# Writing out the engines' step loops of a four-layer graph network kernel

### What is the reference?

```python
def _L0_gnn_ref(...):            # attention over edges, 8 heads, then feed-forward
    scores = jnp.sum(q[src] * k[dst], axis=-1) / math.sqrt(D) + edge_bias
    mx = jax.ops.segment_max(scores, dst, num_segments=N)
    ex = jnp.exp(scores - mx[dst])
    den = jax.ops.segment_sum(ex, dst, num_segments=N)
    wv = v[src] * (ex / den[dst])[:, :, None]
    out = jax.ops.segment_sum(wv, dst, num_segments=N).reshape(N, HID) @ oW + ob
    x = layer_norm(x + out, ln1_g, ln1_b)
    h = jax.nn.gelu(layer_norm(x @ f1W + f1b, lnf_g, lnf_b), approximate=False) @ f2W + f2b
    return layer_norm(x + h, ln2_g, ln2_b)

def _L1_gnn_ref(x, edge_index):  # five hops over the normalised adjacency
    for _ in range(K):
        agg = jax.ops.segment_sum(norm * h[row], col, num_segments=n)
        h = (1.0 - ALPHA) * agg + ALPHA * x

# _L2_gnn_ref: two graph-attention convolutions (4 heads, then 1), each with
#   segment_max, exp, segment_sum over the edges
# _L3_gnn_ref: per relation r of 8, x[src] @ weight[r], averaged over the destination

x = _layernorm(x + _L0_gnn_ref(...), axis=-1)
x = _layernorm(x + _L1_gnn_ref(x, edge_index), axis=-1)
x = _layernorm(x + _L2_gnn_ref(...), axis=-1)
x = _layernorm(x + _L3_gnn_ref(...), axis=-1)
```

### What does the change do?

The two helpers that ran a body over the steps, `in_rounds` and `in_steps`, no longer open a loop on the engine: they call the body once for each step with plain numbers. Every caller changes only in its arguments. The steps, their order, their waits and their data are the same. Other loops (`in_pairs`, the hops' `tiles`, ScalarE's loop in the feed-forward) are as they were.

```diff
--- before.py
+++ after.py
...
@@ -73,16 +73,11 @@
         body(i * 2 + 1, 1, i)
 
 
-def in_rounds(eng, n, ring, body):
-
-
-    for s in range(ring):
-        body(s, s, 0)
-    with eng.Fori(1, n // ring - 1) as i:
-        for s in range(ring):
-            body(i * ring + s, s, i)
-    for s in range(ring):
-        body(n - ring + s, s, n // ring - 1)
+def in_rounds(n, ring, body):
+
+
+    for j in range(n):
+        body(j, j % ring, j // ring)
 
 
 def within(step, n=NG):
...
@@ -927,7 +922,7 @@
                     finish(dve, m.ps_o[:, k, 1, 0:D].unsqueeze(1), bass.ds(i * B + 4, 1))
                     dve.drain().then_inc(s_out, 1)
                 stage(0, 0)
-                in_rounds(dve, NT // B, 2, body)
+                in_rounds(NT // B, 2, body)
 
             @block.tensor
             def _(pe):
...
@@ -1076,7 +1071,7 @@
                         fill(i * 2 + s8 // RING)
                     sp.wait_ge(s_gather[s], gathers_done(base[s], s8, i))
                     sp.dma_start(m.rows_dram[:, cols(j), :], got[:, s, :, 0:D]).then_inc(s_spill[s], 16)
-                in_rounds(sp, NG, HOTS, body)
+                in_rounds(NG, HOTS, body)
                 for t in range(NG // RING, VT):
                     fill(t)
                 sp.wait_ge(s_fill, 16 * VT)
...
@@ -1135,7 +1130,7 @@
                     if s > 0 and began(r):
                         send(r, rk, s - 1)
                 turn(0, 0)
-                in_rounds(pe, NG, HOTS, body)
+                in_rounds(NG, HOTS, body)
                 send(last_round - 1, (last_round - 1) % 2, RING - 1)
                 turn_scores(last_round)
                 turn_back(last_round)
...
@@ -1418,7 +1413,7 @@
 
                 differences(0, 0)
                 dve.drain().then_inc(s_d, 1)
-                in_rounds(dve, NG, RING, body)
+                in_rounds(NG, RING, body)
                 for j in (NG - 2, NG - 1):
                     add(j, j % 2)
                     dve.drain()
...
@@ -1936,16 +1931,10 @@
     dve.tensor_tensor(parts[2], rest, parts[1], ALU.subtract)
 
 
-def in_steps(eng, n, ring, tail, body):
-
-
-    whole = n // ring
-    for s in range(ring):
-        body(s, s, 0)
-    with eng.Fori(1, whole - 1) as i:
-        for s in range(ring):
-            body(i * ring + s, s, i)
-    for j in range((whole - 1) * ring, n + tail):
+def in_steps(n, ring, tail, body):
+
+
+    for j in range(n + tail):
         body(j, j % ring, j // ring)
 
 
...
@@ -2259,7 +2248,7 @@
                 dve.memset(acc, 0.0)
                 dve.memset(tops[:, :, 0:1], -BIG)
                 dve.drain()
-                in_steps(dve, NG, STEPS, LAG + 3, body)
+                in_steps(NG, STEPS, LAG + 3, body)
 
         near = -(-SELF_LOOPS // P)
         loop_rows = got[:, :, :, :].rearrange("p s u d -> p (s u d)")[:, 0:near * D].rearrange("p (t d) -> p t d", t=near)
...
```

More of the change, by code:

```diff
@@ L945, in body @@
                     last.then_inc(s_mm, 1)
-                in_rounds(pe, NT // B, 2, body)
+                in_rounds(NT // B, 2, body)
             @block.scalar
@@ L954, in body @@
                     act.copy(rows_t[:, k, 4, :], turned[k][:, 1, 0:P]).then_inc(s_trc, 1)
-                in_rounds(act, NT // B, 2, body)
+                in_rounds(NT // B, 2, body)
 def layer_norm(nc, sem, m, tag, rows, gain=None, shift=None, add=None, scatter=0):
@@ L1174, in _ @@
                 copy(0, 0)
-                in_rounds(act, NG, HOTS, body)
+                in_rounds(NG, HOTS, body)
                 stage_scores(last_round)
@@ L1257, in _ @@
                 dve.memset(tops[:, :, :, :], -BIG)
-                in_rounds(dve, NG, HOTS, body)
+                in_rounds(NG, HOTS, body)
                 scan(last_round)
@@ L1315, in body @@
                     sp.dma_start(rows[:, s % 2, :, :], m.rows_dram[:, cols(j), :]).then_inc(s_rows[s % 2], 16)
-                in_rounds(sp, NG, RING, body)
+                in_rounds(NG, RING, body)
             @block.gpsimd
@@ L1348, in body @@
                     last.then_inc(s_ex, 1)
-                in_rounds(pe, NG, RING, body)
+                in_rounds(NG, RING, body)
                 total(NG - 2, RING - 2)
@@ L1375, in _ @@
                 copy(0, 0)
-                in_rounds(act, NG, RING, body)
+                in_rounds(NG, RING, body)
             @block.vector
@@ L2091, in _ @@
                 spread_scores(0, 0)
-                in_steps(pe, NG, STEPS, LAG + 2, body)
+                in_steps(NG, STEPS, LAG + 2, body)
             @block.scalar
@@ L2139, in _ @@
                 copy(1, 1)
-                in_steps(act, NG, STEPS, LAG, body)
+                in_steps(NG, STEPS, LAG, body)
             @block.vector
```

### What does the profiler show before the change?

The page is one execution under the profiler, slowest core; times in us unless marked ns, Lnnn a source line. Parts: engine busy times, 40 slices in busy tenths (PEclk is TensorE's granted clock), DMA queues, the critical chain, the costliest instruction groups (busy, mean ns, idle before and its releaser), DMA issues. The chain is left out here.

```text
span 9502.4 us, 169445 instructions
## 1 busy us (share of the span) xinstructions
PE 6854.3 (72%) x40368; PEld 5196.2 (55%) x40369; DVE 4824.0 (51%) x17111; ACT 3132.2 (33%) x8262; POOL 4348.2 (46%) x4441
## 2 busy tenths in 40 slices
PE   5447676699651899999999946666557777577774
PEld 5136666577531565656565635555445555267774
DVE  5546666555555433333332255555655555644444
ACT  1024444477420000000000036666356666033332
POOL 1667777477664000000000046666367776067775
PEclk9656666699875999999999955555555555766666
DMA  3568888533100455555555422222232223212223
GB/s 104 92 171 257 257 259 255 119 79 78 45 0 14 160 184 178 184 181 184 177 183 180 172 43 48 47 47 46 32 58 50 50 50 46 110 51 51 51 51 48
DMA packets 584435, 1043.82 MB, mean 110 GB/s; under 512 B 168420, under 2 KB 413524, under 8 KB 549074
## 3 DMA queue, kind: packets, MB, share of 16 engines
q1 hardware_dynamic: 397602, 742.43, 24.1%
q0 software_dynamic: 155168, 284.37, 13.6%
q10 hardware_dynamic: 31248, 13.00, 0.8%
HBM read 851.64 MB, written 187.79 MB: 109 GB/s over the span
## 5 line engine op out<-in xcount | busy, mean ns | idle before, releaser
L1808 PE MATMUL ps_o<-hop_parts,hop_adj 128*128 128x384 bf16 x12985 | 2164.2, 327 | 238.3 <-DVEq L1843 238.3
L1808 PEld LDWEIGHTS ps_o<-hop_parts,hop_adj 128*128 128x128 bf16 x12985 | 1274.3, 98 | 1088.8 <-DVEq L1843 226.7
L1006 POOL TENSOR_TENSOR ln_l_rstd<-ln_l_var,minus_half 128x50 f32<-128x50 f32 x4 | 33.5, 8366 | 2617.3 <-DVE ln_l_var L991 2617.3
L2014 POOL DMA_INDIRECT g2p_got<-table_g,src_idx x832 | 812.3, 976 | 484.2 <-issue 214.5
L2014 POOL DMA_INDIRECT g1p_got<-table_g,src_idx x832 | 801.2, 963 | 465.1 <-issue 215.7
L1456 POOL DMA_INDIRECT r_got<-table_r,rel_idx x832 | 812.8, 977 | 437.1 <-issue 223.9
L1060 POOL DMA_INDIRECT a_got<-table_vq,src_idx x832 | 823.6, 990 | 409.6 <-issue 238.5
L730 POOL DMA_INDIRECT adj_dram<-t_val,t_idx x782 | 818.9, 1047 | 279.5 <-issue 250.2
L953 ACT COPY g1w_t<-ps_t 128x512 f32<-128x512 f32 x5 | 2.9, 585 | 2621.4 <-PE ps_t L937 2621.4
L2157 DVE TENSOR_TENSOR gat_sums<-gat_sums,ps_o 128x132 f32 (+1 forms) x1560 | 454.4, 291 | 628.5 <-issue 473.0
L1847 DVE TENSOR_REDUCE hop_total<-ps_o 128x128 f32<-128x384 f32 x265 | 147.8, 558 | 1216.2 <-PE ps_o L1818 1089.4
(11 more groups left out here) (509 smaller groups left out, 13975.0 us busy)
## 6 DMA issues: line engine op xcount, KB each, us to landing
hop_adj<-adj_dram SPq DMA_DIRECT2D x265, 1568.0 KB, 6.8
adj_dram<-zeros SPq DMA_DIRECT2D x53, 1568.0 KB
acc<-key_dram SPq DMA_DIRECT2D x208, 256.0 KB, 4.1
rows_dram<-a_got SPq DMA_DIRECT2D x208, 256.0 KB, 4.6
v_rows<-rows_dram SPq DMA_DIRECT2D x208, 256.0 KB
table_r<-rel_o SPq DMA_DIRECT2D x50, 512.0 KB, 2.6
a_got<-table_vq,src_idx POOLq DMA_INDIRECT x832
g1p_got<-table_g,src_idx POOLq DMA_INDIRECT x832
```

The lines of the kernel that those rows point to most:

```text
L1808: last = pe.matmul(bank(at), adj[slot][:, s * P:(s + 1) * P], rows(hop, s), start=(s == 0), stop=(s == TILES - 1 and extra))
L2014: pool.indirect_dma_start(got[:, j % STEPS, u, :], None, table, bass.IndirectOffsetOnAxis(ap=m.src_idx[:, c:c + 1], axis=0)).then_inc(s_ga ...
```

### How long did it take before?

| | |
|---|---|
| median of 3 runs | 9501.28 us (9490.69 to 9504.94) |
| the profiled execution | 9504.73 us |
| its span | 9502.4 us, 169445 instructions |
| TensorE (PE) busy | 6854.3 us, 72%, 40368 matmuls |
| VectorE (DVE) busy | 4824.0 us, 51% |
| ScalarE (ACT) busy | 3132.2 us, 33% |
| GpSimd (POOL) busy | 4348.2 us, 46% |
| instruction queues q14, q8 | 2.82 MB and 1.20 MB |

### Did it help?

New time over old: 0.9822, so faster.

The kernel takes 9330.2 us (median of 4 runs, 9323.53 to 9333.36) against 9499.62 us before: ratio 0.9822, 95% interval 0.9805 to 0.9839, 169 us less.

What follows compares the result with a forecast made beforehand. The prediction took VectorE, which feeds the other engines, as held back by jumps and register arithmetic, above a floor of GpSimd's gathers. Gains 40 + 10 + 35 + 105 + 15 = 205 us gave about 9300 us, between 9110 and 9500.

Steps and rivals of the forecast that it cites:

- The direction: Whole kernel: faster, about 9300 us; chances 0.78 faster, 0.07 within 0.2%, 0.15 slower.
- the straight code's price: Five passes: fetching code through shared DMA engines could lag 0.3 us a step, ending near 9600 us; chance of slower 0.15.
- Jumps in graph attention: VectorE's loop turns in the two graph-attention passes: some 40 us gained in the first, 10 us in the second.
- Register arithmetic: VectorE, score and both graph-attention passes: 0.2 us a step gained, about 35 us each, 105 us.
- The value pass: 1.38 us gap at each turn of 4 steps; 0.7 us of it gained for 50 turns, 35 us.
- The relation pass: 1065 us from first to last gather, near GpSimd's limit, so only 15 us gained.
- The floor: GpSimd's 832 gathers at 0.95 us, plus about 0.26 us idle between two: some 1010 us a pass.
- The sum of 205 us: Whole kernel's gain: 40 + 10 + 35 + 105 + 15 us, so about 9300 us.

### Why the time fell, and where the prediction was right and wrong

The change replaced the loops of four engines by straight code in all edge passes, the projections and the feed-forward, and took the kernel from 9499.6 to 9330.2 us. The cause is VectorE's own instruction program. With VectorE's loops alone written out the kernel took 9339.0 us; with those of TensorE, ScalarE and SyncE alone it took 9501.4 us, no gain (ratio 1.0007). The gain has two parts of about the same size: VectorE's loop in the score pass written out alone gave 86 us (9410.9 us), its two loops in the graph-attention passes alone gave 87 us (9410.0 us).

1. The direction, and the straight code's price. The prediction said faster, about 9300 us, since jumps and register arithmetic go, and named as the danger that the straight code has to be fetched. The time is 30 us above the point and within the range. Instruction queues carried 8.23 MB instead of 4.02 MB, and VectorE's longest wait for "issue" in 1000 us of the score pass was 1.2 us, in front of an operation that had waited up to 1.0 us before as well. The danger did not show there. One small cost is open: GpSimd's scatters took 8 to 12 us longer in the three kernels in which VectorE's value loop was straight (740 to 744 us instead of 731.9 us), and no run tells whether the fetched code or the faster loop's own transfers did it.

2. Jumps in graph attention: right, too small in the first pass and too large in the second. Forecast were 40 us and 10 us. With 3 turns instead of 15, and registers kept, the first pass went from 1185.2 to 1134.2 us, 51 us, the second from 1119.1 to 1112.7 us, 6 us. What stands behind these jumps in the trace is a new fetch of code. In the first pass of the kernel before, VectorE sat idle 5.7 to 6.3 us after each of its 14 jumps, and 0.98 us at the end of the last turn, where it does not jump:

```profile
...
6689.96 0.29 DVE L2157 TENSOR_TENSOR gat_sums<-gat_sums,ps_o 128x132 f32 x1 [0.98 <-issue]
...
```

The DMA queues of the 7 us around one of the jumps (6197.9 to 6205 us; packets, MB, share) have three packets of instructions:

```profile
...
q14 instruction: 3, 0.02, 1.2%
...
```

Over the whole first graph-attention pass this queue shows

```profile
...
q14 instruction: 107, 0.88, 0.2%
...
```

and over the score pass, with as many steps,

```profile
...
q14 instruction: 16, 0.13, 0.0%
...
```

The second graph-attention pass has 94, the value pass 6 and the relation pass 10. The queue is not VectorE's alone, but VectorE's score loop written out alone raised the 16 to 54. The Trainium skill, page "Runtime: NRT & Kernel Launch", section "Instruction fetch mechanics", says that fetching ahead is sequential and that a taken branch to code outside the small window held for the engine forces a fetch before it can go on. The trace agrees. The wait goes with the number of instructions in a turn and not with its steps: counted in the trace, VectorE has 446 and 410 in a turn of the two graph-attention loops, 274 in the score pass, 89 and 95 in the value and relation passes. After the jumps of the latter three it waited at most some 0.7, 1.4 and 0.7 us, and when the turns of these three loops were made 12 and 25 times as long, the one jump left in each was followed by 4.82, 4.85 and 3.37 us.

3. Register arithmetic: right in kind, mis-sized. The prediction took 0.2 us a step of VectorE, about 35 us, for each of three passes. In the score pass it was 85.6/208 = 0.41 us a step, and the jumps had no part in it that shows: with 2 turns instead of 24, registers kept, nothing was gained, and with VectorE's values plain 91 us (1096.0 us). Three kinds of operations take an address or an awaited value from a register; each had sat idle 0.2 to 0.3 us before it started (51.2, 47.1 and 35.8 us in 1000 us), and with plain numbers 1.8, 10.5 and 0.9 us were left. How much of it is addresses and how much awaited values was not tried apart. In graph attention what the few-turn kernel left to gain was 1134.2 - 1107.9 = 26 us and 1112.7 - 1090.8 = 22 us, less than 35, though that still holds two jumps in each pass (3.9 us of idle time after either one in the first). Only a part of it is VectorE's: with its loops alone written out the two passes took 1118.7 and 1104.8 us, and the last 11 and 14 us came only with the other engines written out too.

4. The value pass: this step failed. The prediction gave 35 us for the 1.38 us gaps at 50 turns, taking TensorE as what limits the pass. Most of such a gap stood in front of the same operation in every step (0.88 to 0.98 us). The loop did get 50.6 us shorter (694.2 to 643.6 us), and the kernel gained nothing of it: the pass ends when GpSimd has issued its 540 scatters, 8.5 us before VectorE goes on, and VectorE's wait for that grew from 16.0 to 78.4 us. With this pass alone written out the kernel took 9499.3 us against 9498.8 us. The wait of 16.0 us was there to be read before the change: VectorE's loop already ended 16 us ahead of the scatters, so a shorter loop could bring nothing.

5. The relation pass: forecast 15 us, measured none (1065.8 and 1069.6 us). It runs at the rate of GpSimd's gathers. The floor that the prediction put at 1010 us was itself too low: the gathers keep GpSimd busy for 812.8 us and it issues them with 223.9 us of idle time between, 1037 of the 1065 us, so the 15 us should have been near zero. Differences of this size mean little in this pass: it took 1056.5, 1058.2 and 1064.1 us in three kernels in which its code was not changed.

The sum of 205 us stands against 51 + 6 us of turns, 86 us in the score pass, 26 + 22 us of the rest in graph attention, -11 us in the value pass and -4 us in the relation pass, 176 us by the two profiles. 50 us went wrongly to two passes that GpSimd bounds, and 51 us were missing in the score pass: the total came near by luck, since these two errors cancel.

What is not settled: how long the wait for the fetch is. Where only the value pass was written out, the untouched loops of the two graph-attention passes changed their turn step from 9.41 to 7.68 us and from 7.44 to 8.87 us, though the first of them has 107 packets of instructions on q14 in both kernels. That the place of the loop in memory decides it fits, but no run moved a loop and nothing else.

### What carries over to other kernels?

Look first at the engine that the others wait for, and in its rows at idle time "issue" in front of single operations: here 0.2 to 0.3 us for each operation whose address or awaited value came from a register, and up to 6.3 us at the turn of a loop so long in instructions that its code was fetched again each turn. Writing out that one engine's loops gave 160 of 169 us; the same for three others gave nothing. Before counting a gap inside a pass as gain, see which engine ends the pass: two of the five passes were held by GpSimd's indirect DMAs and gave nothing.

### What did the hardware show unexpectedly?

- A loop that no edit touched became 28 us faster in one pass (1185.2 to 1157.2 us) and 21 us slower in another (1119.1 to 1140.3 us) when code ahead of them in the program was written out. An experiment that changes the length of a program can move the cost of its later loops by as much as many changes are worth; here the two nearly cancelled. It need not: with VectorE's score loop alone written out, the two passes stayed within 3 us (1182.6 and 1117.3 us).
- Twice as many instruction bytes (8.23 against 4.02 MB) cost nothing that the times show in the score pass, where the slices of the page after show 279 to 281 GB/s of DMA traffic. In the value pass 8 to 12 us of longer scatters may be their cost.
